# One gather in ten handed to SP: row copies through a block in memory

## The chip, the cores and the metric

The kernel runs on one core of a Trainium2 chip. Its time is the device time of one execution in microseconds (us); beside each median stands what single runs gave. The engines are TensorE (PE, its weight loads PEld), VectorE (DVE), ScalarE (ACT), GpSimd (POOL) and SP, which only issues transfers and waits. A letter q behind an engine (SPq) means its sequencer.

## The reference

Two graph layers over 6250 nodes with 128 features and 106,250 edges sorted by target, cut to what matters here:

```python
# layer 1, per edge: an 8-64-64-128 MLP of the edge weight gives w; xs, xv are up-projected node rows
ss, vv = xs[senders], xv[senders]                       # gather 1: one 512-byte row per edge
msg = segment_sum(products of w, ss, vv and the edge vector, receivers)
x = layernorm(x + msg @ W_out / 16)
# layer 2, per edge
msgs = relu(concat(x[src], x[dst], edge_attr) @ mW1 + mb1) @ mW2 + mb2   # gather 2, on x @ mW1[0:128]
agg = segment_mean(msgs, dst)
x = layernorm(x + layernorm(MLP(concat(x, agg)) + x) * gamma + beta)
```

All arithmetic is in 32-bit floats, apart from parts split exactly into bf16. The change touches only how rows reach the core's memory, in both layers.

## The kernel before

**Tiles and stages.** Edges go in tiles of 128 and groups of 8 tiles (`TPG`), 1024 edges; there are 104 groups (`NG`). Each layer is a loop over the groups. For a group n, slot s = n % 2, SP loads the node numbers (`ids`, 128 x 16), GpSimd gathers the eight tiles of rows with eight indirect transfers of 128 rows of 512 bytes each (L737 from `x_table`, L819 from `src_table`) into `gx[s]`, VectorE multiplies them with TensorE's results (L1859 to L1873 in layer 1, L2132 in layer 2), and TensorE sums them per target node through one-hot matrices (L1270, L1527). ScalarE has the activations. Between the passes of layer 1, finished stretches of nodes are turned into layer 2's tables.

**Order of the work.** It is written out by hand: every engine has its own program and counts on semaphores. `run_steps` peels `head` steps and loops over the rest two by two; all of GpSimd's gathers go through it with a head of 2, SP's `load_edges` with a head of 26, SP's `load_edges2` with a head of 2.

- GpSimd, layer 1 (`gather`): for group n it waits for `ids` of n and for `mid_ready` of n - 2 (VectorE has read `gx[s]`), then issues eight gathers. Layer 2 (`gather2`) does the same with `sums_ready`.
- SP, layer 1 (`load_edges`): for group n it waits until the gathers of n - 2 have landed, loads `ids` (L525), waits for a product of TensorE (`h1_mm`) and issues three transfers of `emb_in` (L531), on which TensorE's MLP (L1217, L1238) waits.
- SP, layer 2 (`load_edges2`): the same wait, `ids` (L615), then `rel_in` (L619), a register load of a window's start (L620), the edge attributes (L623) and the window's rows (L625).
- `hold(eng)` is one increment of a semaphore that nobody waits for, put behind a wait.

GpSimd issues twelve plain transfers (L700) of 64 rows each, of the weights, at the start of the kernel: rows of 4 bytes (`b`), of 256 and 512 (`w`) and of 128 (`w_out`).

Of the kernel before, what the change touches and what calls it, by code (L numbers as in the profile page):

```python
# [36 lines left out]
P = 128  # L37
# [41 lines left out]
OPEN2 = OPEN1 + 4  # L79
OPEN3 = NG - 1  # L80
CONST1, CONST2 = 7, 5
LN_EPS = 1e-5
SQ3 = 3.0 ** 0.5
OUT_SCALE = 1.0 / ((2 * MUL) ** 0.5 * 16.0)
# [59 lines left out]
        step(n, n % slots, n // slots)  # L144


def run_passes(eng, head, step, plan, stop=NG):

    half = BODY // 2
    for n in range(head):
        step(n, n % 2, n // 2)
    if SIDE_LAG * BODY > head:
        with eng.Fori(0, SIDE_LAG - head // BODY) as i:
            for s in range(BODY):
                step(i * BODY + (head + s), s % 2, i * half + (head + s) // 2)
# [30 lines left out]
def gnn_kernel(nc, a, out):  # L188
    with ExitStack() as ctx:
        def sb(name, shape, dt=F32):  # L190
            return ctx.enter_context(nc.sbuf_tensor(name, shape, dt))
# [7 lines left out]
        def dram(name, shape, dt=F32):  # L199
            return nc.dram_tensor(name, shape, dt).ap()  # L200
# [2 lines left out]
        x_table = dram("x_table", [NP, F])  # L203
        src_table = dram("src_table", [NP, F])
        dst_table = dram("dst_table", [NP, F])
        emb_d = [dram(f"emb_d{k}", [NH * NB, HALF], BF16) for k in range(3)]
        rel_d = dram("rel_d", [NG, GROUP], BF16)
        base_i_d = dram("base_i_d", [NG, 1], I32)
# [14 lines left out]
        rhat = sb("rhat", [P, NT, 3])  # L223
        rel = sb("rel", [P, NT])
        dcol = sb("dcol", [P, NT])
        base_sb = sb("base_sb", [1, NG], I32)
        gen_i = sb("gen_i", [1, 1], I32)

        w_up = sb("w_up", [P, F])
# [191 lines left out]
        iota_placed = sem("iota_placed")  # L421

# [25 lines left out]
        out_stored = pair("out_stored")  # L448

        passed = sem("passed")  # L450

        def hold(eng):

            eng.sem_inc(passed, 1)
# [13 lines left out]

        @block.sync
        def _(sp):  # L470

            def load_xt(n, s, r):
                if live(n - 4, NC):
# [44 lines left out]
            def load_edges(n, s, r):  # L518
                if isinstance(n, int) and n % EMB_GROUPS == 0:

                    k = n // EMB_GROUPS
                    sp.wait_ge(emb_stored[k % 2], 48 * last(max(n // 2, 1), 2, k % 2))
                if live(n - 2, NG):
                    sp.wait_ge(gathered[s], 128 * r)
                    sp.dma_start(ids[s][:], a["ids"][bass.ds(n * P, P), :]).then_inc(  # L525
                        ids_loaded[s], 16)
                    sp.wait_ge(h1_mm, n - 1)
                row = 0
                for e in range(3):
                    times = sum(c[0] == e for c in combos)  # L530
                    sp.dma_start(  # L531
                        emb_in[s][row:row + 2 * NB * times, :],
                        along(emb_d[e][bass.ds(n * 2 * NB, 2 * NB), :], 0, times)).then_inc(
                            emb_loaded[s], 16)
                    row += 2 * NB * times
                if isinstance(n, int) and n == 1:
                    sp.wait_ge(rel_ready, 1)
                    sp.dma_start(rel_d, rel_row_b).then_inc(rel_out, 16)
                if isinstance(n, int) and n == N_LATE:
                    sp.wait_ge(zero_set, 3)  # L540
                    for rows in (src_rows, dst_rows):
                        sp.dma_start(rows[:, SPARE:NP // P, :],
                                     x1n[:, SPARE:NP // P, :]).then_inc(rel_out, 16)
                if isinstance(n, int) and n < N_LATE:
                    sp.dma_start(*late_loads[n]).then_inc(late_in, 16)
                if isinstance(n, int) and n % 2 == 1 and 1 <= n // 2 < NE:
                    store_emb(n // 2)
                if isinstance(n, int) and n == HEAD + 1:
                    for k in range(2):
                        sp.wait_ge(emb_stored[k], 48 * last(NE, 2, k))  # L550
            run_steps(sp, NG, 0, HEAD + 2, load_edges)


            def node_phase():
# [57 lines left out]
            def load_edges2(n, s, r):  # L612
                if live(n - 2, NG):
                    sp.wait_ge(gathered2[s], 128 * r)
                    sp.dma_start(ids[s][:], a["ids"][bass.ds(n * P, P), :]).then_inc(  # L615
                        ids2_loaded[s], 16)
                if live(n - 2, NG):
                    sp.wait_ge(rel_spread, n - 1)
                sp.dma_start(rel_in[s][:], rel_d[bass.ds(n, 1), :]).then_inc(rel_loaded[s], 16)  # L619
                base = sp.value_load(base_sb[0:1, bass.ds(n, 1)], min_val=0, max_val=NP - W)  # L620
                if live(n - 2, NG):
                    sp.wait_ge(pre_mm, n - 1)
                sp.dma_start(onehot_t[s][WR:P, :], a["attr_rows"][bass.ds(n, 1), :, :]).then_inc(  # L623
                    pre_loaded[s], 16)
                sp.dma_start(bwin[s][0:WR, :], dst_table[bass.ds(base, WR), :]).then_inc(  # L625
                    pre_loaded[s], 16)
            run_steps(sp, NG, 0, 2, load_edges2)

# [50 lines left out]
        def _(pool):  # L679
# [47 lines left out]
            for s in range(4):  # L727
                pool.wait_ge(xt_stored[s], 16 * last(NC, 4, s))

            def gather(n, s, r):  # L730
# [68 lines left out]
                run_steps(pool, steps, 2, 4, finish)  # L799

            def gathers2(general):
                def gather2(n, s, r):
                    pool.wait_ge(ids2_loaded[s], 16 * r + 16)
                    if live(n - 2, NG):
                        pool.wait_ge(sums_ready, n - 1)
                        hold(pool)
                    if general:
                        for t in range(TPG):
                            pool.indirect_dma_start(
                                out=gb[s][:, t, :], out_offset=None, in_=dst_table,  # L810
                                in_offset=bass.IndirectOffsetOnAxis(
                                    ap=ids[s][:, TPG + t:TPG + t + 1], axis=0),
                            ).then_inc(gathered_b[s], 16)
                        pool.wait_ge(gathered_b[s], 128 * r + 128)
                        hold(pool)
                    final = not general and isinstance(n, int) and n == NG - 1
                    for t in range(LAST_T if final else TPG):
# [5 lines left out]
                run_steps(pool, NG, 0, 2, gather2, peel=2)  # L823

            general = pool.value_load(gen_i[0:1, 0:1], min_val=0, max_val=1)
            with pool.If(general == 1):
# [10 lines left out]
        def _(act):  # L837
# [23 lines left out]
            def stage_xt(n, s, r):  # L861
# [14 lines left out]
                if isinstance(n, int) and n == 7:  # L876
                    act.wait_ge(ranges_out, 48)
                    for dst, src in ((base_all, base_f_d), (span_all, span_d)):
                        act.dma_start(dst, src.rearrange("g h -> (g h)").unsqueeze(0).broadcast_to(
                            [P, NG])).then_inc(ranges_in, 16)  # L880
                    act.dma_start(base_sb[:], base_i_d.rearrange("g h -> (g h)").unsqueeze(
                        0)).then_inc(ranges_in, 16)
                if isinstance(n, int) and n == 6:

# [784 lines left out]
        def _(dve):  # L1669
# [10 lines left out]
            dve.tensor_copy(ps[:, CONST1, 0:W], iota_i[:]).then_inc(iota_placed, 1)  # L1680
# [327 lines left out]
            dve.wait_ge(iota_placed, 1)  # L2008
# [99 lines left out]
            def layer2(general):  # L2108
                if general:
                    dve.wait_ge(tab_ready, NC)  # L2110
                dve.tensor_copy(ps[:, CONST2, 0:W], iota_n[:]).then_inc(iota_placed, 1)
                dve.wait_ge(iota_placed, 2)

                def step(n, s, r, beside=()):
                    o = 1 - s
# [278 lines left out]
```

## Time and profile before

| | |
|---|---|
| time, median of 3 runs | 2204.09 us (2203.71 to 2205.44) |
| the profiled execution: its time, its span | 2203.45 us, 2201.7 us |
| layer 1's gathers, first to last start | 47.7 to 1105.3 us |
| layer 2's gathers, first to last start | 1126.2 to 2181.4 us |
| busy: PE / DVE / ACT / POOL | 1618.3 / 1313.2 / 533.7 / 1602.6 us |
| transfers | 162.31 MB, mean 74 GB/s |

The profiled execution is one run; its instructions carry times from the start of its span. A bracket behind an instruction of a timeline is the time for which its engine did nothing before it, and what ended that: an instruction of another engine, a transfer, or "issue" where nothing recorded did.

### The profile page before, as it was taken

The page shows a single profiled execution, that of the slowest core. Times are in us where ns is not written, and L with a number is a line of the kernel's source. Part 1 is how long each engine was busy: PE and PEld are TensorE (multiplying, and loading weights), DVE is VectorE, ACT ScalarE, POOL GpSimd, SP SyncE. Part 2 cuts the span into 40 slices and gives each one's busy share as a digit, 9 for nine tenths or more (in the row PEclk, how much of TensorE's full clock was granted, in tenths as well). Part 3 has the DMA queues.
Part 4 walks back from the last instruction along what each step waited for, and adds up shares of the span by engine and source line. Part 5 has one row for each costly group of instructions (what it writes and reads, how often), then busy time and mean ns, then how long its engine had stood idle before and what let it go on. Part 6 is the DMA issues. An engine that isn't in the chain of part 4 may idle for free.

```text
span 2201.7 us, 33492 instructions
## 1 busy us (share of the span) xinstructions
PE 1618.3 (74%) x10547; PEld 1365.7 (62%) x10649; DVE 1313.2 (60%) x2086; ACT 533.7 (24%) x670; POOL 1602.6 (73%) x1692
## 2 busy tenths in 40 slices
PE   3888887878888878788765666666677665766676
PEld 3666666767677767677655656555566555655564
DVE  6767776666756666667643434455455455455567
ACT  3233322222221222223222221222222222222222
POOL 4777777777777777777757777777777777777774
PEclk7898999999999999899988787888777888787787
DMA  8333232222223222232222222222222222222221
GB/s 200 83 99 87 80 87 79 68 77 80 73 73 81 69 74 81 68 82 79 82 61 61 62 59 62 59 67 65 58 66 63 62 65 63 62 64 65 67 64 51
DMA packets 156585, 162.31 MB, mean 74 GB/s; under 512 B 62164, under 2 KB 127240, under 8 KB 156384
## 3 DMA queue, kind: packets, MB, share of 16 engines
q0 software_dynamic: 53568, 109.16, 18.9%
q1 hardware_dynamic: 71459, 36.82, 6.1%
q10 hardware_dynamic: 31485, 15.39, 2.6%
q8 instruction: 42, 0.69, 0.1%
q14 instruction: 31, 0.25, 0.0%
HBM read 142.44 MB, written 18.76 MB: 73 GB/s over the span
## 4 chain that ended last, share of the span: by engine, by line
POOL 53%; issue 26%; DVE 7%; DMA 6%; PE 5%; DVEq 1%; ACT 1%; POOLq 1%; SPq 0%; ACTq 0%
POOL gx L819 32%; POOL gx L737 21%; DMA gx<-x_table,ids 5%; DVE mid L1868 2%; PE ps L1270 1%; PE ps L1238 1%; DMA x_table<-mid 1%; DVE mid L1870 1%; DVEq L1829 1%; DVE mid L1873 1%; DVE dot L1865 1%; DMA emb_in<-emb_d 1%; DVE mid L1861 0%; DVE prod L1859 0%; POOLq L140 0%
## 5 line engine op out<-in xcount | busy, mean ns | idle before, releaser
L737 POOL DMA_INDIRECT gx<-x_table,ids x831 | 791.1, 952 | 292.8 <-issue 246.5
L819 POOL DMA_INDIRECT gx<-src_table,ids x831 | 790.6, 951 | 270.2 <-issue 264.7
L1270 PE MATMUL ps<-onehot,mid 128*128 128x128 f32 x3324 | 393.3, 277 | 2.1 <-DVE acc L1833 1.2
L1270 PEld LDWEIGHTS ps<-onehot,mid 128*128 128x128 f32 x3324 | 385.4, 194 | 8.7 <-issue 5.8
L1238 PE MATMUL ps<-w,hid 128*128 128x128 f32 x1664 | 253.2, 317 | 183.5 <-DMA emb_in<-emb_d 118.6
L2132 DVE TENSOR_TENSOR mid<-ps,gx 128x1024 f32<-128x1024 f32 x103 | 126.1, 1224 | 357.6 <-DMA gx<-src_table,ids 356.8
L1496 PEld LDWEIGHTS ps<-bwin,onehot_t 128*128 128x128 f32 x1648 | 301.9, 283 | 58.7 <-issue 58.7
L1496 PE MATMUL ps<-bwin,onehot_t 128*128 128x128 f32 x1648 | 328.4, 380 | 0.0
L1483 PE MATMUL ps<-rel_in,ones_bf 1*128 1x512 bf16 x208 | 78.1, 462 | 327.3 <-DMA rel_in<-rel_d 281.0
L1859 DVE TENSOR_TENSOR prod<-gx,ps 128x768 f32<-128x768 f32 (+1 forms) x105 | 99.2, 945 | 294.3 <-DMA gx<-x_table,ids 294.3
L1238 PEld LDWEIGHTS ps<-w,hid 128*128 128x128 f32 x1664 | 246.3, 230 | 41.4 <-ACT hid L955 38.3
L1807 DVE TENSOR_TENSOR onehot<-ps,rel 128x1024 f32<-128x1024 f32 x208 | 252.9, 1216 | 0.1
L1527 PEld LDWEIGHTS ps<-onehot,hrelu 128*128 128x128 f32 x1632 | 230.7, 224 | 6.6 <-issue 5.3
L1527 PE MATMUL ps<-onehot,hrelu 128*128 128x128 f32 x1632 | 232.8, 304 | 0.0
L1483 PEld LDWEIGHTS ps<-rel_in,ones_bf 1*128 1x128 bf16 x208 | 11.9, 96 | 345.4 <-issue 238.6
L1086 ACT CAST onehot_b<-onehot 128x1024 bf16<-128x1024 f32 x103 | 107.6, 1045 | 420.1 <-DVE onehot L1807 420.1
L1088 ACT ACTIVATE hrelu<-mid 128x1024 f32<-128x1024 f32 x103 | 108.9, 1057 | 374.4 <-DVE mid L2132 365.2
L2120 DVE TENSOR_SCALAR onehot_t<-ps,iota_p 125x1024 f32<-125x1024 f32 x104 | 132.0, 1269 | 96.6 <-PE ps L1483 96.5
L955 ACT ACTIVATE hid<-ps,b 128x512 f32<-128x512 f32 x104 | 71.5, 687 | 483.2 <-PE ps L1230 483.2
L1217 PEld LDWEIGHTS ps<-emb_in,w_all 128*128 128x128 bf16 x104 | 10.2, 98 | 229.4 <-DMA emb_in<-emb_d 172.9
L1833 DVE TENSOR_TENSOR acc<-acc,ps 128x256 f32 x205 | 85.1, 415 | 72.4 <-PE ps L1527 27.8
L1230 PE MATMUL ps<-hid,w 128*128 128x512 f32 x208 | 118.0, 649 | 0.0
(225 smaller groups left out, 1512.8 us busy)
## 6 DMA issues: line engine op xcount, KB each, us to landing
gx<-x_table,ids POOLq DMA_INDIRECT x831, 2.6
gx<-src_table,ids POOLq DMA_INDIRECT x831, 2.5
emb_in<-emb_d SPq DMA_DIRECT2D x208, 48.0 KB
bwin<-dst_table SPq DMA_DIRECT2D x104, 62.5 KB
emb_d<-onehot_t SPq DMA_DIRECT2D x39, 128.0 KB, 2.7
mid<-in_x_t SPq DMA_DIRECT2D x13, 256.0 KB, 5.9
x_table<-mid ACTq DMA_DIRECT2D x13, 256.0 KB, 6.0
ids<-in_ids SPq DMA_DIRECT2D x208, 8.0 KB, 1.6
```

Source lines behind the costliest of these rows:

```text
L737: pool.indirect_dma_start(out=gx[s][:, t, :], out_offset=None, in_=x_table, in_offset=bass.IndirectOffsetOnAxis(ap=ids[s][:, t:t + 1], axi ...
L819: pool.indirect_dma_start(out=gx[s][:, t, :], out_offset=None, in_=src_table, in_offset=bass.IndirectOffsetOnAxis(ap=ids[s][:, t:t + 1], a ...
L1086: act.copy(onehot_b[s][:], onehot[s][:])
L1088: act.activation(hrelu[s][:], sums[s], ACT.Relu).then_inc(relu_done, 1)
L1230: pe.matmul(ps[:, 1, :], w1[:], hid[s][:, 0, :], start=True, stop=True).then_inc(h2_mm, 1)
L1238: mm = pe.matmul(ps[:, 2 + 2 * s + h, t * F:t * F + F], hid[s][:, 1, t * P:t * P + P], w2[:, h, :], start=False, stop=(t == 3))
L1270: mm = pe.matmul(outs[c], mid[s][:, t, c * F:c * F + F], onehot[s][:, t, :], start=(t == 0), stop=(t == stop - 1))
L1496: mm = pe.matmul(ps[:, 2 * o + t // 4, col:col + F], onehot_t[o][:, t * P:t * P + P], bwin[o][:], start=True, stop=True)
L1527: mm = pe.matmul(ps[:, 4, c * W:c * W + W], hrelu[s][:, t, :] if c == 0 else ones_bf[:], onehot[s][:, t, :] if c == 0 else onehot_b[s][:, ...
L1807: return dve.tensor_tensor(onehot[s][:], along(ps[:, bank, 0:W], 1, TPG), along(rel[:, bass.ds(n * TPG, TPG)], 2, W), ALU.is_equal)
L2120: dve.tensor_scalar(onehot_t[s][0:WR, :], ps[0:WR, 6:8, :].rearrange("p b e -> p (b e)"), iota_p[0:WR, 0:1], None, ALU.is_equal).then_inc( ...
L2132: add = dve.tensor_tensor(sums[o], pre, gx[o][:], ALU.add)
```

## The change

In some groups the eighth tile is no longer gathered by GpSimd. Its 128 rows are copied one at a time by SP, each with a transfer of its own from the table to a block `row_d` of 128 rows in memory, and GpSimd brings the block in with one plain transfer. SP spreads the copies over the steps of a cycle: cycle 10 in layer 1, from group 26 on (7 cycles; steps 1 to 9 copy 15 rows each, the last one 8), and cycle 12 in layer 2, from group 2 on (8 cycles; steps 1 to 11, 12 rows each, the last one 8). The group at a cycle's end is the one with the copied tile. In step 0 SP loads the 128 node numbers of that tile (4 bytes each, 64 apart in memory) into a row; in each copying step it loads that step's numbers into registers. At the end of the last step it waits until all rows have landed.

A new helper `run_cycles` takes the place of `run_steps` for these four programs: a peeled head (26 groups in layer 1, also for GpSimd, and 2 in layer 2), a loop whose body is one whole cycle, and the rest peeled. `base_sb` becomes a row of a larger tile that also holds the 128 node numbers, and one semaphore of VectorE (`iota_placed`) is replaced by another one's counts.

```diff
+ROW_HEAD1, ROW_CYCLE1 = HEAD + 2, 10
+ROW_HEAD2, ROW_CYCLE2 = 2, 12
+ROWS_STEP = 16 * P + 16
+ROWS_DONE1 = (NG - ROW_HEAD1) // ROW_CYCLE1 * ROWS_STEP
...
+def run_cycles(eng, head, step, cycle):
+    for n in range(head):
+        step(n, n % 2, n // 2, None)
+    cycles = (NG - head) // cycle
+    with eng.Fori(0, cycles) as i:
+        for s in range(cycle):
+            step(i * cycle + (head + s), s % 2, i * (cycle // 2) + (head + s) // 2, (i, s))
+    for n in range(head + cycles * cycle, NG):
+        step(n, n % 2, n // 2, None)
...
+        row_d = dram("row_d", [P, F])
...
+            def load_row_ids(n):
+                sp.dma_start(row_ids, a["ids"][bass.ds(n * P, P), TPG - 1:TPG].rearrange(
+                    "p t -> t p"), allow_slow_non_contiguous=True).then_inc(rows_in, 16)
+
+            def fetch_rows(at, cycle, table, done):
+                i, s = at
+                count = -(-P // (cycle - 1))
+                first, end = (s - 1) * count, min(P, s * count)
+                if s == 1:
+                    sp.wait_ge(rows_in, i * ROWS_STEP + (done + 16))
+                    hold(sp)
+                _, nodes = nc.values_load_multi_w_load_instructions(
+                    row_ids[:, first:end], engines=[mybir.EngineType.SP], min_val=0,
+                    max_val=NP - 1, skip_runtime_bounds_check_because="node numbers")
+                for j, node in enumerate(nodes):
+                    sp.dma_start(row_d[first + j:first + j + 1, :],
+                                 table[bass.ds(node, 1), :]).then_inc(rows_in, 16)
+                if s == cycle - 1:
+                    sp.wait_ge(rows_in, i * ROWS_STEP + (done + ROWS_STEP))
+                    hold(sp)
...
                 if live(n - 2, NG):
                     sp.wait_ge(gathered[s], 128 * r)
+                    if at:
+                        hold(sp)
                     sp.dma_start(ids[s][:], a["ids"][bass.ds(n * P, P), :]).then_inc(
                         ids_loaded[s], 16)
+                    if at and at[1] == 0:
+                        load_row_ids(n + ROW_CYCLE1 - 1)
                     sp.wait_ge(h1_mm, n - 1)
+                    if at:
+                        hold(sp)
...
+                if at and at[1]:
+                    fetch_rows(at, ROW_CYCLE1, x_table, 0)
-            run_steps(sp, NG, 0, HEAD + 2, load_edges)
+            run_cycles(sp, ROW_HEAD1, load_edges, ROW_CYCLE1)
...
-                for t in range(LAST_T if final else TPG):
+                tiles = TPG - 1 if at and at[1] == ROW_CYCLE1 - 1 else TPG
+                for t in range(LAST_T if final else tiles):
...
+                if tiles < TPG:
+                    pool.wait_ge(rows_in, at[0] * ROWS_STEP + ROWS_STEP)
+                    hold(pool)
+                    pool.dma_start(gx[s][:, TPG - 1, :], row_d).then_inc(gathered[s], 16)
-            run_steps(pool, NG, 0, 2, gather, peel=2)
+            run_cycles(pool, ROW_HEAD1, gather, ROW_CYCLE1)
```

Layer 2's `load_edges2` and `gather2` get the same edits, with `src_table`, `ROW_CYCLE2` and one more `hold` of SP.

## Rows read from the trace of the kernel before

**Rows 1.** The page: busy us (share of the span) x instructions of each engine.
```profile
PE 1618.3 (74%) x10547; PEld 1365.7 (62%) x10649; DVE 1313.2 (60%) x2086; ACT 533.7 (24%) x670; POOL 1602.6 (73%) x1692
```
**Rows 2.** The page: the chain that ended last, shares of the span by engine.
```profile
POOL 53%; issue 26%; DVE 7%; DMA 6%; PE 5%; DVEq 1%; ACT 1%; POOLq 1%; SPq 0%; ACTq 0%
```
**Rows 3.** GpSimd's groups (busy us, mean ns, idle us before, what ended it); landing (us).
```profile
L737 POOL DMA_INDIRECT gx<-x_table,ids x831 | 791.1, 952 | 292.8 <-issue 246.5 <-DMA x_table<-mid 25.2 <-DVE mid L1873 20.8
L819 POOL DMA_INDIRECT gx<-src_table,ids x831 | 790.6, 951 | 270.2 <-issue 264.7 <-DMA src_table<-hid 4.6 <-DVE mid L2132 0.9
...
gx<-x_table,ids POOLq DMA_INDIRECT x831, 2.6
```
**Rows 4.** GpSimd's timeline in layer 1: start us, us, instruction.
```profile
708.30 0.94 POOL L737 DMA_INDIRECT gx<-x_table,ids  x1 [0.30 <-issue]
709.55 0.94 POOL L737 DMA_INDIRECT gx<-x_table,ids  x1 [0.30 <-issue]
...
715.79 0.94 POOL L737 DMA_INDIRECT gx<-x_table,ids  x1 [0.30 <-DVE mid L1873]
...
719.54 0.94 POOL L737 DMA_INDIRECT gx<-x_table,ids  x1 [0.30 <-issue]
```
**Rows 5.** GpSimd's timeline in layer 1, two gathers after a longer gap.
```profile
620.94 0.94 POOL L737 DMA_INDIRECT gx<-x_table,ids  x1 [2.68 <-issue]
...
762.50 0.94 POOL L737 DMA_INDIRECT gx<-x_table,ids  x1 [2.08 <-issue]
```
**Rows 6.** GpSimd's groups: its plain transfers.
```profile
L700 POOL DMA_DIRECT2D b<-in_mlp_b x4 | 2.6, 658 | 0.0
L700 POOL DMA_DIRECT2D w<-in_mlp_w x4 | 2.4, 600 | 0.0
L700 POOL DMA_DIRECT2D w_out<-in_w_out x4 | 2.1, 545 | 0.0
```
**Rows 7.** SP's waits: for what, us in total, times, longest us.
```profile
SPq L615 <- DMA gx<-src_table,ids: 721.2, 102, 8.9
SPq L525 <- DMA gx<-x_table,ids: 662.5, 99, 10.9
```
**Rows 8.** Timeline of all engines in layer 1, one step.
```profile
710.96 0.95 DVE L1859 TENSOR_TENSOR prod<-gx,ps 128x768 f32<-128x768 f32 x1 [2.32 <-DMA gx<-x_table,ids]
711.05 0.34 SPq L525 DMA_DIRECT2D ids<-in_ids  x1
711.79 2.38 SPq L531 DMA_DIRECT2D emb_in<-emb_d  x3
...
715.11 0.41 DVE L1873 TENSOR_TENSOR mid<-ps,dot 128x256 f32<-128x256 f32 x1
...
717.06 3.46 PE L1238 MATMUL ps<-w,hid 128*128 128x128 f32 x16 [1.76 <-DMA emb_in<-emb_d]
...
721.00 0.95 DVE L1859 TENSOR_TENSOR prod<-gx,ps 128x768 f32<-128x768 f32 x1 [3.93 <-DMA gx<-x_table,ids]
721.06 0.34 SPq L525 DMA_DIRECT2D ids<-in_ids  x1
```
**Rows 9.** Timeline of SP in layer 2, one step and the next one's start.
```profile
1501.50 0.36 SPq L615 DMA_DIRECT2D ids<-in_ids  x1
...
1503.35 0.28 SPq L623 DMA_DIRECT2D onehot_t<-in_attr_rows  x1
1503.82 0.26 SPq L625 DMA_DIRECT2D bwin<-dst_table  x1
1511.41 0.36 SPq L615 DMA_DIRECT2D ids<-in_ids  x1
```
**Rows 10.** Instructions of three lines: duration ns min/median/max, first and last start us.
```profile
L619 SPq DMA_DIRECT2D rel_in<-rel_d x104: 227/231/300, 1127.5 to 2165.9; - x104
...
L620 SPq TENSOR_LOAD <-base_sb x104: 440/449/550, 1127.9 to 2166.2; - x104
...
L454 POOLq EVENT_SEMAPHORE  x204: 17/17/4365, 67.8 to 2166.9; - x102
```

More of the change, by code:

```diff
@@ L225, in gnn_kernel @@
         dcol = sb("dcol", [P, NT])
-        base_sb = sb("base_sb", [1, NG], I32)
+        base_rows = sb("base_rows", [64, P], I32)
+        base_sb, row_ids = base_rows[0:1, 0:NG], base_rows[32:33, :]
         gen_i = sb("gen_i", [1, 1], I32)
@@ L420, in gnn_kernel @@
         range_step = sem("range_step")
-        iota_placed = sem("iota_placed")
         side2_cnt, side2_means, side2_zstep, side2_stored = (
@@ L450, in gnn_kernel @@
         passed = sem("passed")
+        rows_in = sem("rows_in")
         def hold(eng):
@@ L516, in _, with load_edges @@
             assert len(late_loads) == N_LATE < HEAD - 3
-            def load_edges(n, s, r):
-                if isinstance(n, int) and n % EMB_GROUPS == 0:
+            def load_edges(n, s, r, at):
+                if isinstance(n, int) and n < ROW_HEAD1 and n % EMB_GROUPS == 0:
                     k = n // EMB_GROUPS
@@ L611, in _, with load_edges2 @@
                 sp.wait_ge(side_stored, 32 * EARLY + 1)
-            def load_edges2(n, s, r):
+            def load_edges2(n, s, r, at):
                 if live(n - 2, NG):
                     sp.wait_ge(gathered2[s], 128 * r)
+                    if at:
+                        hold(sp)
                     sp.dma_start(ids[s][:], a["ids"][bass.ds(n * P, P), :]).then_inc(
                         ids2_loaded[s], 16)
+                if at and at[1] == 0:
+                    load_row_ids(n + ROW_CYCLE2 - 1)
                 if live(n - 2, NG):
                     sp.wait_ge(rel_spread, n - 1)
+                    if at:
+                        hold(sp)
                 sp.dma_start(rel_in[s][:], rel_d[bass.ds(n, 1), :]).then_inc(rel_loaded[s], 16)
@@ L622, in load_edges2 @@
                     sp.wait_ge(pre_mm, n - 1)
+                    if at:
+                        hold(sp)
                 sp.dma_start(onehot_t[s][WR:P, :], a["attr_rows"][bass.ds(n, 1), :, :]).then_inc(
@@ L626, in load_edges2 @@
                     pre_loaded[s], 16)
-            run_steps(sp, NG, 0, 2, load_edges2)
+                if at and at[1]:
+                    fetch_rows(at, ROW_CYCLE2, src_table, ROWS_DONE1)
+            run_cycles(sp, ROW_HEAD2, load_edges2, ROW_CYCLE2)
             def last_phase():
@@ L728, in _, with gather @@
                 pool.wait_ge(xt_stored[s], 16 * last(NC, 4, s))
-            def gather(n, s, r):
+            def gather(n, s, r, at):
                 pool.wait_ge(ids_loaded[s], 16 * r + 16)
@@ L801, in gathers2, with gather2 @@
             def gathers2(general):
-                def gather2(n, s, r):
+                def gather2(n, s, r, at):
                     pool.wait_ge(ids2_loaded[s], 16 * r + 16)
@@ L816, in gather2 @@
                     final = not general and isinstance(n, int) and n == NG - 1
-                    for t in range(LAST_T if final else TPG):
+                    tiles = TPG - 1 if at and at[1] == ROW_CYCLE2 - 1 else TPG
+                    for t in range(LAST_T if final else tiles):
                         late = final and t >= HALF_T
@@ L822, in gather2 @@
                         ).then_inc(gathered_b[s] if late else gathered2[s], 16)
-                run_steps(pool, NG, 0, 2, gather2, peel=2)
+                    if tiles < TPG:
+                        pool.wait_ge(rows_in, at[0] * ROWS_STEP + (ROWS_DONE1 + ROWS_STEP))
+                        hold(pool)
+                        pool.dma_start(gx[s][:, TPG - 1, :], row_d).then_inc(gathered2[s], 16)
+                run_cycles(pool, ROW_HEAD2, gather2, ROW_CYCLE2)
             general = pool.value_load(gen_i[0:1, 0:1], min_val=0, max_val=1)
@@ L880, in stage_xt @@
                             [P, NG])).then_inc(ranges_in, 16)
-                    act.dma_start(base_sb[:], base_i_d.rearrange("g h -> (g h)").unsqueeze(
+                    act.dma_start(base_sb, base_i_d.rearrange("g h -> (g h)").unsqueeze(
                         0)).then_inc(ranges_in, 16)
@@ L1679, in _ @@
             dve.tensor_copy(iota_p[:], part_i[:, 0:1])
-            dve.tensor_copy(ps[:, CONST1, 0:W], iota_i[:]).then_inc(iota_placed, 1)
+            dve.tensor_copy(ps[:, CONST1, 0:W], iota_i[:])
             dve.tensor_scalar(part_i[:, 1:2], part_i[:, 0:1], NB - 1, None,
@@ L2006, in rest_phase @@
                 dve.tensor_copy(rest_tab[2][:, 1:2, :], quad(ps[:, 4, 0:F])).then_inc(x1t_kept, 1)
-            dve.wait_ge(iota_placed, 1)
+            dve.wait_ge(consts, 1)
             dve.wait_ge(acc_cleared, 2)
@@ L2110, in layer2 @@
                     dve.wait_ge(tab_ready, NC)
-                dve.tensor_copy(ps[:, CONST2, 0:W], iota_n[:]).then_inc(iota_placed, 1)
-                dve.wait_ge(iota_placed, 2)
+                dve.tensor_copy(ps[:, CONST2, 0:W], iota_n[:]).then_inc(consts, 1)
+                dve.wait_ge(consts, 2)
                 def step(n, s, r, beside=()):
```

## The prediction

> **What bounds the kernel now.** I read the page's head first: of a span of 2201.7 us GpSimd is busy 1602.6 us, as long as TensorE (1618.3), and VectorE 1313.2 [rows 1]. Busy time alone does not say which of two full engines binds, so the chain of waits comes next: 53% of it is GpSimd's own work and 26% "issue", TensorE has 5% and VectorE 7% [rows 2]. GpSimd's groups say what that is: 831 gathers of 952 ns in layer 1 and 831 of 951 ns in layer 2, with 292.8 and 270.2 us of idle time in front of them that nearly all reads "issue", so nothing else was being waited for [rows 3]. The timeline shows the beat: from 709.55 to 719.54 lie the eight gathers of one group, 9.99 us, so one gather takes GpSimd 1.249 us: 0.94 of work and 0.30 of issue [rows 4]. The gather at 715.79 is the one marked as released by VectorE, three before the group's first at 719.54: GpSimd's sequencer meets a wait that far ahead of the work it guards. 208 groups at that beat are 2,076 of the 2,202 us. What matters to the end is GpSimd's time per gather, and everything that could make GpSimd wait.
>
> The beat has one flaw. At 620.94 and 762.50 the gap is 2.68 and 2.08 us instead of 0.30, 142 us (14 groups, 112 gathers, seven passes of the two-group loop) apart [rows 5]. Over a layer: 292.8 - 25.2 (the start) - 831 x 0.30 leaves 18 us in layer 1 and 270.2 - 4.6 - 249 leaves 17 us in layer 2 [rows 3]. At 1.8 us each, fourteen of them are 25 of these 35 us. They have no releaser in the profile.
>
> SP, which loads indices and small operands, is mostly idle: it waited 662.5 us in 99 waits for gathers in layer 1 and 721.2 us in 102 in layer 2, 6.7 and 7.1 us per group [rows 7]. That idle time is what the change spends.
>
> **What it removes.** The loops cover 104 - 26 = 78 groups in layer 1, in 78 // 10 = 7 cycles, and 102 in layer 2, in 102 // 12 = 8 cycles. One gather goes per cycle, 15 in all: 15 x 1.249 = 18.7 us of GpSimd.
>
> **What it adds on GpSimd.** 15 plain transfers of 128 rows of 512 bytes. Before, GpSimd issues plain ones only at the start: twelve of 64 rows each, busy 2.6 + 2.4 + 2.1 = 7.1 us, 0.59 each, and those of 4-byte rows (658 ns) are no shorter than those of 256 and 512 bytes (600) or of 128 (545) [rows 6]: the bytes hardly count. The lower bound for 128 rows is that 0.59, if the price is per transfer; if it goes by rows it is 2 x 0.59 = 1.18, and with 0.30 of issue on top 1.48, more than the gather it replaces. I take 0.8, nearer the lower end: the twelve are the only rows of that kind, and they lie without a gap between them. The gain is 15 x (1.249 - 0.8) = 6.7 us; the bounds make it +9.9 and -3.5. The two new waits in front cost GpSimd nothing while SP is on time: they are met three gathers ahead of the work [rows 4]. The other bookkeeping on GpSimd (longer loop bodies, the peeled head of 26 groups) hides behind the same lead.
>
> **What it adds on SP.** Per cycle: one load of 128 node numbers, then 128 row copies, 15 per group in layer 1 (and 8 in the last) and 11 or 12 in layer 2 (12 and 8), and one register load of as many values ahead of each batch. A one-row transfer issues in 231 ns [rows 10]. The register and move work in front of a transfer with an address from a register is what lies between the end of the one at 1503.35 and the start at 1503.82: 0.19 us [rows 9]. So 0.42 us a row. A register load took 449 ns for one value [rows 10]; no row shows one of 15. As one instruction it is at least 0.45; as 15 separate ones 6.7 us. The call takes the whole slice at once, which I read as one instruction, so I take the near end, 0.45, and keep the far one.
>
> Layer 1, one step of SP: indices at 711.05 to the end of the third transfer of `emb_in` at 714.17 is 3.1 us, 0.2 ahead of it for its registers, and 0.1 for the added semaphore increments (17 ns the instruction [rows 10]): 3.4. Then 15 x 0.42 = 6.3 and 0.45: 10.15 us, where the beat gives 10.01 (711.05 to 721.06) [rows 8]. SP falls 0.15 us behind per group, eight groups long: 1.2 us. What that meets: VectorE finished with a buffer at 715.52 and GpSimd's next gathers into it began at 719.54, 4.0 us later [rows 4, 8]; the gathers land 2.6 us after issue [rows 3], which fixes which group is which (708.30 + 2.6 is the product at 710.96 [rows 4, 8]). In front of VectorE, TensorE's product, which had waited for `emb_in`, ended 717.06 + 3.46 = 720.52 and VectorE used it at 721.00, 0.5 later [rows 8]. So SP may be 4.5 us late before GpSimd feels it. The last step of a cycle has 8 rows and waits for their landing (some 2.6): 3.4 + 3.4 + 0.45 + 2.6 = 9.9; the first one has no rows and regains more than 5 us, less 1 us for the load of node numbers. Each cycle thus starts afresh.
>
> Layer 2: indices at 1501.50 to the end at 1504.08 is 2.6, with 0.3 more as above 2.9; 12 x 0.42 + 0.45 = 5.5; together 8.4 us of 10. Indices issued at 1511.41 are there some 2 us on, and their gathers start 7 us or so later [rows 9]. Nothing is late.
>
> For that register load the Trainium skill (Runtime: NRT & Kernel Launch, Instruction fetch mechanics) gives about 200 ns per register, in bulk too. By it the load of 15 is, as an estimate, 0.45 + 14 x 0.2 = 3.25 us, the step 12.95 and the kernel at some 2,330 us (rival 4's case); the trace agrees with 449 ns for the first register and shows no second.
>
> **The sum.** The other edits (one semaphore fewer on VectorE, the table of node numbers in one tile) touch nothing on the chain: 0. The profiled execution took 2203.45 us with its span of 2201.7; 2203.45 - 6.7 = 2196.7, and the median of the three is 0.64 above it: 2197.4 us, -0.3%.
>
> **Rivals.** (1) SP becomes the bound in layer 1. Place: the fetch behind `emb_in`. The step has room up to 10.0 + 4.5 / 8 = 10.55 us; from there 0.1 us more per step costs 0.8 us a cycle and 5.6 us in seven. At 10.55 + 0.12 the gain is gone, at 10.75 the kernel is slower. The estimate is 10.15, so 0.6 us decides: 0.04 us a row or a register. With 0.1 us per further register the load is 1.85, the step 11.55, the loss 7 x (8 x 1.55 - 4.5) = 55 us and the time 2,252. With separate loads (6.7) it is 16.4, 7 x (8 x 6.4 - 4.5) = 327 us, 2,524. For it: the margin is thin, and a transfer from memory to memory has no row here (several-descriptor ones took up to 0.75 us of SP, 711.79 [rows 8]). Against: single instructions, single descriptors. (2) The plain transfer costs what a gather costs, or SP's lateness eats most of the gain: 2,200 to 2,208. Generating the description of 128 rows may be all of the 0.94 us. (3) The 2 us stalls belong to the loop's passes, not to the number of gathers. Seven passes of the old loop and 112 gathers are the same thing, so the trace cannot tell. The changed loops have 7 and 8 passes, so one stall each would remain of seven each: 12 x 1.8 = 21 us more gained, 2,176. Against it: nothing else in the profile happens at a pass, and the branch is hidden by the lead. (4) The batch load reads its values one by one, each further one at half the price of a first one (0.22 us): the load is 3.5, the step 13.2, the loss 7 x (8 x 3.2 - 4.5) = 148 us, 2,345. For and against it nothing but the one-value load of 449 ns [rows 10] can be set.
>
> **Numbers.** My forecast (gain of 4.4 to 11 us, 2,193 to 2,199.7) 0.50; stalls gone 0.08; rival 2 0.17; SP late 0.18; as late as in (4) or worse 0.07. About 0.2%, 4.4 us, is what a measurement of this kernel tells from no change. So faster 0.58, same 0.17, slower 0.25. The range leaves out the stalls' case (0.08) and the worse half of late SP (0.12): 2,185 to 2,240; the likeliest case's own is 2,193 to 2,200.
>
> **What the profile of after would show.** On GpSimd 824 and 823 gathers, and 7 and 8 plain transfers, with their length: 0.5 to 0.8 right, 0.94 and more rival 2. On SP, row copies 0.42 us apart and one register load per batch: its length decides between forecast and rivals 1 and 4. In layer 1 GpSimd's idle time named by a wait for VectorE, or VectorE's for TensorE behind `emb_in`, growing from the second group of a cycle to the ninth, is rival 1. Gaps of 2 us in GpSimd: seven per layer right, one per layer rival 3. The prediction is wrong if SP's wait for gathers in layer 1 is gone.

## The result, and the profile after

The changed kernel takes 2775.86 us (median of four, 2775.56 to 2776.65) where the kernel before took 2204.77 on the same chip (four runs, 2203.71 to 2206.25): a ratio of 1.259, interval 1.2568 to 1.2612, 571 us slower. The prediction was 2197.4 us, in a range that ended at 2240. What was handed over is less than the title says: one group in ten or twelve gave up one of its eight gathers, 15 of 1,662 in all.

The page of the changed kernel, first the busy times, then code fetches (queue 14: packets, MB, share; there were 31 packets before), then the chain by engine:

```profile
PE 1770.4 (64%) x10649; PEld 1474.4 (53%) x10649; DVE 1324.6 (48%) x2086; ACT 535.0 (19%) x670; POOL 1594.4 (57%) x1692
...
q14 instruction: 136, 1.11, 0.1%
...
SPq 64%; issue 18%; DMA 5%; DVE 4%; PE 4%; POOL 4%; ACT 0%; DVEq 0%; ACTq 0%; POOLq 0%
```

GpSimd does a little less work than in [rows 1], in a span 572 us longer. The chain, GpSimd's with 53% in [rows 2], is now SP's with 64%; its line L506, the row copies, holds 39% of the span, and L502, the register loads, 10%. TensorE is busy 152 us longer (its mean granted clock was 0.78, against 0.86 before), but has 4% of the chain, so this is not what the kernel waits for.

GpSimd's groups (busy us, mean ns, idle before it, what ended it), then SP's waits for gathers:

```profile
L797 POOL DMA_INDIRECT gx<-x_table,ids x824 | 783.7, 951 | 670.2 <-DMA ids<-in_ids 377.0 <-issue 245.0 <-DVE mid L1942 25.6
L884 POOL DMA_INDIRECT gx<-src_table,ids x823 | 781.0, 949 | 461.8 <-issue 240.7 <-DMA ids<-in_ids 215.9 <-DMA src_table<-hid 4.6
...
L891 POOL DMA_DIRECT2D gx<-row_d x8 | 4.7, 589 | 1.2 <-DMA row_d<-src_table 1.1
L804 POOL DMA_DIRECT2D gx<-row_d x7 | 4.0, 577 | 8.8 <-DMA row_d<-x_table 8.8
```
```profile
SPq L568 <- DMA gx<-x_table,ids: 195.8, 27, 10.7
SPq L666 <- DMA gx<-src_table,ids: 31.7, 4, 8.3
```

Against [rows 3] the gathers are as long as before, and land as soon (within 0.1 us), so the traffic of the 1,920 row copies did not slow them; but GpSimd waited 377 + 216 = 593 us for node numbers, which SP loads. Against [rows 7] SP's waits for gathers on these lines have gone from 99 to 27 in layer 1 and from 102 to 4 in layer 2 (plus a few at an added `hold`), and none of them lies in a cycle: wherever SP has rows to copy it is behind, and everybody else waits for it. VectorE also waits 466 us for TensorE in layer 1 (L1930; 3.8 before), and TensorE for `emb_in`, but what stops GpSimd is the missing node numbers, and hardly ever VectorE (25.6 us, against 20.8 before).

One step of layer 1 (timeline, all engines):

```profile
486.68 0.35 SPq L568 DMA_DIRECT2D ids<-in_ids  x1
487.31 2.47 SPq L578 DMA_DIRECT2D emb_in<-emb_d  x3
...
493.59 10.49 SPq L506 DMA_DIRECT2D row_d<-x_table  x15
...
500.86 0.94 POOL L797 DMA_INDIRECT gx<-x_table,ids  x1 [0.30 <-issue]
...
504.36 0.36 SPq L568 DMA_DIRECT2D ids<-in_ids  x1
505.01 2.50 SPq L578 DMA_DIRECT2D emb_in<-emb_d  x3
506.93 0.94 POOL L797 DMA_INDIRECT gx<-x_table,ids  x1 [5.13 <-DMA ids<-in_ids]
```

From one `ids` to the next SP needs 17.68 us, where GpSimd's beat is 10.0 [rows 4]. 3.1 of it are the old work, 3.8 lie between the end of `emb_in` (489.78) and the first copy (493.59), and 10.49 are the fifteen copies. GpSimd ends its group at 501.80 and stands still until the node numbers of the next one land.

The two new kinds of instruction of SP (ns min/median/max, first and last start): the register loads in layer 1, in its second and its first copying step of a cycle, and in layer 2; then the copies of both layers.

```profile
L502 SPq TENSOR_LOAD <-base_rows x62: 1056/3583/3948, 332.1 to 1395.1; - x62
...
L502 SPq TENSOR_LOAD <-base_rows x1: 3587/3587/3587, 489.8 to 489.8; - x1
...
L502 SPq TENSOR_LOAD <-base_rows x1: 1732/1732/1732, 474.3 to 474.3; - x1
...
L502 SPq TENSOR_LOAD <-base_rows x88: 777/1001/1021, 1534.2 to 2681.2; - x88
...
L506 SPq DMA_DIRECT2D row_d<-src_table x1024: 492/492/1492, 1535.3 to 2687.9; - x171
...
L506 SPq DMA_DIRECT2D row_d<-x_table x896: 492/492/1352, 318.5 to 1402.2; - x180
```

A copy takes 492 ns, 0.675 us from start to start, against the 231 ns of [rows 10]: the trace lists it as 16 pieces of 32 bytes, where `rel_in` is one piece of 2,048. A load is one instruction, as foreseen, but fifteen numbers take 3.59 us, or half of that where the batch begins at a multiple of 16 bytes (steps 1 and 5: byte 0 and byte 240); layer 2's twelve numbers begin at multiples of 48 bytes and take 1.0 us. So six of the eight steps with fifteen rows last 17.2 to 17.7 us, and the two with the short loads 15.5 and 16.1.

The end of a cycle in layer 2: SP's branch (start to start), SP's and GpSimd's timelines.

```profile
L157 SPq COMPARE_BRANCH  x1: 58/58/58, 1667.1 to 1667.1; - x1
...
L157 SPq FUSED_REGOPS  x1: 69/69/69, 1669.6 to 1669.6; - x1
```
```profile
1660.30 5.25 SPq L506 DMA_DIRECT2D row_d<-src_table  x8
1672.06 0.38 SPq L666 DMA_DIRECT2D ids<-in_ids  x1
```
```profile
1667.57 0.58 POOL L891 DMA_DIRECT2D gx<-row_d  x1
1674.69 0.97 POOL L884 DMA_INDIRECT gx<-src_table,ids  x1 [6.53 <-DMA ids<-in_ids]
1677.88 0.94 POOL L884 DMA_INDIRECT gx<-src_table,ids  x1 [2.21 <-issue]
```

6.5 us pass between SP's last copy and the next `ids`: 1.4 until the rows have landed, then the jump back: 2.5 us of nothing behind the branch and some 2 more right before the transfer; the few instructions between them take the rest. The Trainium skill (Runtime: NRT & Kernel Launch, Instruction fetch mechanics) says that a taken branch to code outside the pages at hand waits for a fetch of it; the trace agrees, with these 2.5 us where the two-group loop had 0.24, and with the code packets that went from 31 to 136.

The books of the changed kernel: block transfers of layer 1 follow each other at 156.9 us (462.98 to 1404.57 in six cycles), of layer 2 at 146.1 us (1667.57 to 2690.54 in seven), against 100 and 120 us at the old beat: 7 x 57 + 8 x 26 = 607 us. The old loop also had its 2 us gaps [rows 5], 1.3 us for 10 groups and 1.5 for 12, so some 21 of these 607 us are no loss, and some 10 are gained by the blocks: 576 us. Measured by layer, first to last gather, it is 1443 - 1058 = 385 and 1243 - 1055 = 188 us.

### The profile page after: what moved, and what is told of

Its sections match the earlier page's. It is cut to its first block, busy times and chain, and to the rows that moved or that the text cites. A ratio compares the mean times of both kernels' runs of the same rounds, so it can differ in the third digit from the quotient of the medians.

```text
span 2774.2 us, 39525 instructions
## 1 busy us (share of the span) xinstructions
PE 1770.4 (64%) x10649; PEld 1474.4 (53%) x10649; DVE 1324.6 (48%) x2086; ACT 535.0 (19%) x670; POOL 1594.4 (57%) x1692
## 4 chain that ended last, share of the span: by engine, by line
SPq 64%; issue 18%; DMA 5%; DVE 4%; PE 4%; POOL 4%; ACT 0%; DVEq 0%; ACTq 0%; POOLq 0%
SPq L506 39%; SPq L502 10%; SPq L578 6%; POOL gx L797 2%; DMA gx<-x_table,ids 2%; SPq L675 2%; POOL gx L884 2%; SPq L666 1%; SPq L680 1%; PE ps L1339 1%; SPq L568 1%; SPq L682 1%; SPq L674 1%; PE ps L1565 1%; PE ps L1307 1%
## 5 line engine op out<-in xcount | busy, mean ns | idle before, releaser
L1339 PE MATMUL ps<-onehot,mid 128*128 128x128 f32 x3324 | 404.4, 282 | 2.1 <-DVE acc L1902 1.2
L1339 PEld LDWEIGHTS ps<-onehot,mid 128*128 128x128 f32 x3324 | 398.9, 199 | 9.0 <-issue 5.9
L1552 PE MATMUL ps<-rel_in,ones_bf 1*128 1x512 bf16 x208 | 94.2, 548 | 474.8 <-DMA rel_in<-rel_d 450.1
L1565 PEld LDWEIGHTS ps<-bwin,onehot_t 128*128 128x128 f32 x1648 | 333.4, 309 | 74.1 <-issue 74.1
L1565 PE MATMUL ps<-bwin,onehot_t 128*128 128x128 f32 x1648 | 360.2, 407 | 0.0
L1286 PE MATMUL ps<-emb_in,w_all 128*128 128x512 bf16 x104 | 53.7, 516 | 470.8 <-DMA emb_in<-emb_d 337.7
L1307 PEld LDWEIGHTS ps<-w,hid 128*128 128x128 f32 x1664 | 305.6, 276 | 37.3 <-ACT hid L1024 31.3
L1307 PE MATMUL ps<-w,hid 128*128 128x128 f32 x1664 | 309.6, 364 | 15.8 <-ACT hid L1024 15.7
L1930 DVE TENSOR_TENSOR mid<-ps,gx 128x512 f32<-128x512 f32 (+1 forms) x105 | 71.7, 683 | 510.6 <-PE ps L1307 465.9
L1024 ACT ACTIVATE hid<-ps,b 128x512 f32<-128x512 f32 x104 | 71.4, 687 | 519.5 <-PE ps L1299 519.5
L1030 ACT ACTIVATE hid<-ps,b 128x512 f32<-128x512 f32 x104 | 71.3, 685 | 445.6 <-PE ps L1286 445.5
```

What stands on the lines that cost most here:

```text
L1307: mm = pe.matmul(ps[:, 2 + 2 * s + h, t * F:t * F + F], hid[s][:, 1, t * P:t * P + P], w2[:, h, :], start=False, stop=(t == 3))
L1339: mm = pe.matmul(outs[c], mid[s][:, t, c * F:c * F + F], onehot[s][:, t, :], start=(t == 0), stop=(t == stop - 1))
L1565: mm = pe.matmul(ps[:, 2 * o + t // 4, col:col + F], onehot_t[o][:, t * P:t * P + P], bwin[o][:], start=True, stop=True)
```

## The experiments

Edits are shown against the changed kernel. Ratios are to the kernel before on the same chip; the chips differ (its median was 2204.8, 2206.1, 2205.4 and, for the first four versions, 2211.9 us), so versions measured on different chips are compared by their ratios.

**Taking SP's row work apart**

`e1_block_only` (and `ROWS_STEP` to match):
```diff
-                _, nodes = nc.values_load_multi_w_load_instructions(...)
-                for j, node in enumerate(nodes):
-                    sp.dma_start(row_d[first + j:first + j + 1, :],
-                                 table[bass.ds(node, 1), :]).then_inc(rows_in, 16)
+                if s == 1:
+                    sp.dma_start(row_d, table[0:P, :]).then_inc(rows_in, 16)
```


> Leaves out the register loads and the 128 row copies of each cycle: one copy of the table's first 128 rows fills the block instead, so the tile that comes through the block holds other nodes' rows. What stays is the change on GpSimd: 15 gathers replaced by 15 plain transfers of the block, and the long loop bodies of GpSimd. Theory (SP's step is the bound, GpSimd's part is a gain): a plain transfer is 0.57 to 0.60 us busy and takes some 0.65 us of GpSimd where a gather takes 1.25, so 15 x 0.6 = 9 us less than before, 2196 us. Rival A (GpSimd's new part costs the time: its waits, the landing of the block, its longer loop): at or above 2205 us, up to 2776. Rival B (the 2 us gaps belong to passes of the loop): about 2174 us.

`e2_loads_only` is the same with the register loads left in.

> As the block alone, but with the register loads of every step kept (the values are not used; the tile holds other nodes' rows). Theory (the parts of SP's step add up, and only what goes past the beat of 10 us costs): 3.4 + 3.6 = 7.0 us in layer 1 and 2.9 + 1.0 = 3.9 in layer 2, both under 10, so the same 2196 us as with the block alone. Rival (the unexpected 3.6 us load is the culprit by itself): clearly above 2205 us, in layer 1 only.

`e3_copies_only`:
```diff
-                _, nodes = nc.values_load_multi_w_load_instructions(...)
-                for j, node in enumerate(nodes):
+                for j in range(end - first):
...
-                                 table[bass.ds(node, 1), :]).then_inc(rows_in, 16)
+                                 table[bass.ds(i * P + (first + j), 1), :]).then_inc(rows_in, 16)
```


> The 128 row copies of a cycle are kept, but from row numbers worked out from the loop's counter, without the register loads (the tile holds other nodes' rows). Theory (parts add up): a cycle of layer 1 loses 8 x 3.6 to 1.8 us of loads, 29 us, of its 156, and lasts 127 against a beat of 100; a cycle of layer 2 loses 12 us of 146 and lasts 134 against 120. So 7 x 27 + 8 x 14 = 301 us above 2196, about 2490 us. Rival (loads are the culprit): about 2196 us. Rival (not SP's issue time but the traffic of 1920 small transfers through memory holds up the gathers): about 2776 us, since that traffic is all there.

`e4_sbuf_block`:
```diff
-        row_d = dram("row_d", [P, F])
+        row_d = sb("row_d", [P, F])[:]
```


> The whole change, with the block in the core's own memory (128 partitions x 512 bytes) instead of in HBM. Between two places in HBM each row went out as 16 pieces of 32 bytes at 0.675 us a row; into one partition it should go as one piece, as rel_in does in 0.23 us, so 0.42 us a row. Theory (pieces per transfer set its issue time, SP's step sets the kernel's): a cycle of layer 1 lasts 156 - 128 x 0.255 = 124 us against 100, a cycle of layer 2 113 against 120, so 7 x 24 = 167 us above 2196, about 2365 us. Rival (a row's price is that of an address from a register, whatever the pieces): 2776 us, unchanged.

| | median us | ratio | interval |
|---|---|---|---|
| the block alone | 2196.23 | 0.9927 | 0.9913 to 0.994 |
| loads without copies | 2196.01 | 0.9930 | 0.9917 to 0.9944 |
| copies without loads | 2506.72 | 1.1337 | 1.1316 to 1.1357 |
| all, block in the core's memory | 2342.01 | 1.0592 | 1.0572 to 1.0611 |

Loads of 3.6 us cost nothing when no copies stand behind them, and 0.125 of the kernel before's time when they do (1.259 less the third row's 1.134), some 277 us: what counts is the sum of the step against the beat. Copies alone are over it, loads alone are not, and GpSimd's part of the change is a gain. Without the loads 2490 us were expected and 2507 measured; had the traffic of the copies been to blame, it would have stayed at 2776. With the block in the core's memory 2365 were expected and 2342 measured, where the rival had 2776: a cycle of layer 1 lasted 121 us and not 124, and the 100 us it was set against leave out the 2 us gaps. The block alone shows its price, on GpSimd's timeline in layer 1:

```profile
412.24 0.94 POOL L793 DMA_INDIRECT gx<-x_table,ids  x1 [0.30 <-issue]
413.19 0.61 POOL L800 DMA_DIRECT2D gx<-row_d  x1
414.10 0.98 POOL L793 DMA_INDIRECT gx<-x_table,ids  x1 [0.30 <-issue]
```

No pause stands before a plain transfer: gather, block and next gather begin within 1.86 us instead of 2.50 [rows 4], so a block saves 0.64 us, fifteen of them 9.6. Measured were 15.7; what else there is comes below.

With the block in the core's memory a copy is one piece (the trace says 1 x 512 bytes) at 0.411 us start to start; layer 2's step is then under the beat, and GpSimd waits for node numbers only in layer 1. First the copies of the kernel without register loads, still between two places in memory; then those of the kernel with its block in the core's memory; then the latter's groups of GpSimd:

```profile
L503 SPq DMA_DIRECT2D row_d<-x_table x896: 492/492/1062, 315.1 to 1222.7; - x180
```
```profile
L506 SPq DMA_DIRECT2D row_d<-x_table x896: 224/225/318, 324.3 to 1157.1; - x180
```
```profile
L797 POOL DMA_INDIRECT gx<-x_table,ids x824 | 786.2, 954 | 432.1 <-issue 249.8 <-DMA ids<-in_ids 120.4 <-DVE mid L1942 33.5
L884 POOL DMA_INDIRECT gx<-src_table,ids x823 | 785.0, 954 | 269.8 <-issue 264.0 <-DMA src_table<-hid 4.6 <-DVE mid L2201 0.9
```

A copy between places in memory costs the same 492 ns where no node numbers are loaded, and 225 ns where it ends in the core's memory: the loaded addresses are not the price. Whether it is the 16 pieces or the place where the copy ends is not shown, as both changed at once. The number of pieces alone does not give a price: `bwin`, 125 pieces of 512 bytes into the core's memory, takes SP 0.26 us [rows 9]. Nor do the bytes: the block filled by one copy between places in memory, 16 pieces of 4,096 bytes, took 0.55 to 0.58 us.

**Where a batch begins**

`e9_aligned_loads` (and a guard for the empty batch):
```diff
-                count = -(-P // (cycle - 1))
+                count = 16 if cycle == ROW_CYCLE1 else -(-P // (cycle - 1))
```


> The change as it is, but in layer 1 the rows go in eight batches of 16 numbers (64 bytes, each batch at a multiple of 64) and the ninth step has none; as many copies as before. In the changed kernel a load of 15 numbers took 3.59 us where it began off a multiple of 16 bytes and 1.75 to 1.91 us where it began on one (steps 1 and 5). Theory (the start decides): 8 x 1.8 = 14.4 us of loads a cycle instead of 26.4, 12 us x 7 = 84 us less: 2692 us. Rival (it is the number of registers): 2776 us or more.

2678.21 us, a ratio of 1.2142 (1.2122 to 1.2163), 99 us less than the change at the kernel before's 2205, where 84 were expected. The loads of layer 1, sixteen numbers each:

```profile
L503 SPq TENSOR_LOAD <-base_rows x55: 1331/1485/1497, 332.0 to 1285.3; - x55
```

Sixteen numbers in 1.49 us against fifteen in 3.59: the start decides, and one number more does not cost more. That sixteen are also faster than the fifteen that begin on a multiple of 16 bytes (1.75 and 1.91) stays unexplained. A cycle has 11.8 us of loads instead of 26.3, 14.5 x 7 = 101 us.

**The shape of the loops**

`e5_cycles_only`: the calls of `fetch_rows` and `load_row_ids` left out, `tiles = TPG` in both gathers.

> Only the new shape of the four programs: peeled heads and loop bodies of 10 and 12 groups, all eight tiles gathered by GpSimd as before, SP without any row work. The block alone came out 15.7 us under the kernel before (ratio 0.9927), where 15 replaced gathers at 0.64 us each make 9.6. Theory: GpSimd's branches were hidden anyway, so no change, a ratio of 1.000 (0.998 to 1.002). Rival: the longer bodies are worth the missing 6 us: a ratio of 0.997.

2202.63 us, ratio 0.9986 (0.9977 to 0.9995): some 3 us less, half of the 6 us that the block alone had beyond its 9.6; the rest is within the intervals. It is not in GpSimd's pauses: its group of layer 2 reads

```profile
L876 POOL DMA_INDIRECT gx<-src_table,ids x831 | 791.0, 952 | 270.2 <-issue 265.5 <-DMA src_table<-hid 4.6
```

the same 270.2 us of idle time as [rows 3], with loops of twelve groups instead of two. So the 2 us gaps of [rows 5] stay all seven, and do not belong to passes of the loop. They come every 112 transfers, in the changed kernel too, where the 2.21 us at 1677.88 above are the gap behind the 113th transfer of layer 2, the block counted with the gathers. The first gather began at 44.3 us here and 47.7 before, but over all these profiles it moves between 44.0 and 50.8, so this is no proof of where the 3 us are from. Nor does a long loop body make a long jump by itself: without the row work SP's branch is followed by 0.24 us of nothing, and there are 39 code packets. It takes the 128 copies in the body.

**Steps that fit**

`e6_cycle18` (run twice; the second as `e6_again`):
```diff
-ROW_HEAD1, ROW_CYCLE1 = HEAD + 2, 10
-ROW_HEAD2, ROW_CYCLE2 = 2, 12
+ROW_HEAD1, ROW_CYCLE1 = HEAD + 2, 18
+ROW_HEAD2, ROW_CYCLE2 = 2, 18
```


> The change as it is, with cycles of 18 groups in both layers: 8 rows a step instead of 15 and 12, each load of 8 numbers starting at a multiple of 32 bytes, 4 + 5 = 9 blocks in all. Theory (SP's step against the beat of 10 us decides): layer 1 3.4 + 1.07 + 8 x 0.675 = 9.9 us, layer 2 2.9 + 0.8 + 5.4 = 9.1 us, both within the beat; 9 x 0.64 = 5.8 us gained, a ratio of 0.997 (and 0.994 if the longer bodies bring 6 us too). The 4.5 us of the jump back at a cycle's end fall on the step without rows and cost nothing. Rival (the jump, or SP's last wait for the landing, costs GpSimd time): above 1.000. At 0.1 us more per step in layer 1 nothing is lost yet, since the last step of a cycle has no rows.

> The change with cycles of 18, unaltered, as a yardstick on the same chip: 0.9956 (0.9944 to 0.9968) as before.

`e7_sbuf_cycle12`: the block as in `e4_sbuf_block`, and `ROW_CYCLE1` 12 instead of 10.

> The block in the core's own memory and cycles of 12 groups in both layers: 12 rows a step, loads of 12 numbers at multiples of 48 bytes, 6 + 8 = 14 blocks. Theory: layer 1 3.4 + 1.0 + 12 x 0.42 = 9.4 us, layer 2 2.9 + 1.0 + 5.0 = 8.9 us, both under the beat: 14 x 0.64 = 9.0 us gained, a ratio of 0.996 (0.993 with the 6 us that the block alone had on top). Rival (a plain transfer within the core's memory takes GpSimd longer, or lateness at the jump remains): 0.998 or above.

`e10_wait_after_jump`, against the one before it (one more load of node numbers ahead of layer 1's loop keeps every awaited value above zero):
```diff
+            def load_row_ids(n, i, done):
+                sp.wait_ge(rows_in, i * ROWS_STEP + done)
+                hold(sp)
...
-                if s == cycle - 1:
-                    sp.wait_ge(rows_in, i * ROWS_STEP + (done + ROWS_STEP))
-                    hold(sp)
```


> As the version with the block in the core's memory and cycles of 12, with two edits: the block's tile is placed behind all others, so the addresses of the other tiles are those of the kernel before, and SP waits for the landing of the rows at the start of the next cycle, behind the jump, instead of ahead of it. The earlier version lost 1 to 1.6 us once a cycle in layer 1, at the group behind the jump, and its first gather began at 50.1 us where the others began at 44 to 47. Theory: the waits behind the jump vanish (some 4 us) and the start is at 44 to 47 again: a ratio of 0.9945 (0.993 to 0.996), level with or ahead of the cycles of 18 (0.9956). Rival (the late start is chance, and the losses come from the jump alone): 0.9977 as before.

| | blocks | median us | ratio | interval |
|---|---|---|---|---|
| cycles of 18 | 9 | 2196.65 | 0.9956 | 0.9944 to 0.9968 |
| cycles of 18, again | 9 | 2195.09 | 0.9953 | 0.9939 to 0.9966 |
| block in the core's memory, cycles of 12 | 14 | 2201.14 | 0.9977 | 0.9968 to 0.9987 |
| wait behind the jump | 14 | 2196.00 | 0.9960 | 0.9946 to 0.9973 |

With cycles of 18 the very idea of the change is 0.45% faster than the kernel before: 9 x 0.64 + 3 = 8.8 us by the numbers above, 9.7 and 10.3 measured. In its trace GpSimd waits for SP no longer than its usual 0.30 us:

```profile
L798 POOL DMA_INDIRECT gx<-x_table,ids x827 | 791.9, 958 | 286.4 <-issue 247.6 <-DMA x_table<-mid 22.0 <-DVE mid L1943 13.7
L885 POOL DMA_INDIRECT gx<-src_table,ids x826 | 786.2, 952 | 269.5 <-issue 263.6 <-DMA src_table<-hid 4.6 <-DMA ids<-in_ids 1.2
```

Fourteen blocks should have brought 12 us and brought 5 and 9. Part of it is a late group behind the jump in layer 1, in four cycles of six (3.6 us beyond the usual pauses) and, with the wait moved, in three (3.9 us); this is GpSimd's timeline there, first of cycles of 12, then with the wait moved, and SP's ahead of the latter:

```profile
571.87 0.95 POOL L797 DMA_INDIRECT gx<-x_table,ids  x1 [1.59 <-DVE mid L1942]
```
```profile
567.45 0.94 POOL L798 DMA_INDIRECT gx<-x_table,ids  x1 [2.00 <-DVE mid L1943]
```
```profile
544.91 1.45 SPq L508 DMA_DIRECT2D row_d<-x_table  x4
549.63 0.38 SPq L567 DMA_DIRECT2D ids<-in_ids  x1
551.87 0.61 SPq L494 DMA_DIRECT2D base_rows<-in_ids  x1
```

The expectation failed there: no landing is waited for between the last copy and `ids`, and 3.3 us pass all the same, with 1.5 us more of nothing behind `ids`. The jump alone is enough. The late operands reach GpSimd through TensorE and VectorE, which had waited for `emb_in`. The other part of that expectation came out, the first gather beginning at 46.4 us instead of 50.1 with the tile placed last; whether the place is the cause is open. A start some 3 us late would be most of what else is missing in the first of the two. The steps of layer 1 were also tighter than worked out: twelve numbers took 1.26 us there and not 1.0 as in layer 2, from the same starts. No run explains this.

```profile
L502 SPq TENSOR_LOAD <-base_rows x66: 1036/1260/1829, 321.7 to 1035.2; - x66
```

This makes 3.4 + 1.26 + 12 x 0.411 = 9.6 us of 10. Letting SP bring in the block as well, which would take the 0.6 us of each off GpSimd, was not tried.

## Why the prediction was wrong

**What bounds the kernel**: right. GpSimd's beat of 1.249 us a gather set the time, and taking 15 gathers off it is worth 9.6 us where SP keeps up. **The plain transfer**: 0.59 busy was the lower bound and is the measured length; as no pause stands in front of it, a block saves 0.64 instead of the 0.45 I took.

**SP's step in layer 1**, put at 10.15 us, is the step that failed; it is 17.2 to 17.7 in six of eight cases. Its mechanism, rival 1, was named with its threshold (slower from 10.75 us on), and given 0.18; two of the three terms of the sum were mis-sized:

- the row copy, 0.42 us by the one-piece `rel_in` of [rows 10], is 0.675: 10.1 us a step instead of 6.3. I had written that a transfer from memory to memory had no row here, and that several-descriptor ones took up to 0.75 us, and then took "single descriptors" as given. With the block in the core's memory the 0.42 came out, at 0.411. (The row at 711.79 gives 0.79 us each for three.)
- the register load, 0.45 us, is 3.59 in most steps, halfway between the bounds of 0.45 and 6.7; rival 4's 3.5 had it. The estimate from the Trainium skill (Runtime: NRT & Kernel Launch, Instruction fetch mechanics), 3.25 us, is near that too, but not to the 1.75 to 1.9 us of the same fifteen numbers; and the 449 ns of a single one are over twice its 200, so "agrees" was too much said. What moves the price is where the batch begins: the same fifteen numbers take 1.75 to 1.9 us from a multiple of 16 bytes on, sixteen 1.49, twelve 1.0 to 1.26.
- the old work, 3.4 us: right.

**The path to GpSimd** was another one for most of the loss. Rival 1 had SP's lateness arrive through `emb_in`, TensorE and VectorE, and its sign was to be GpSimd's wait for VectorE. With steps 7 us over the beat the node numbers themselves are late, and 377 us of GpSimd's idle time in layer 1 end with them, against 25.6 with VectorE. The forecast path shows behind the jump, in a group that already has its node numbers:

```profile
482.13 0.94 POOL L797 DMA_INDIRECT gx<-x_table,ids  x1 [4.44 <-DVE mid L1942]
```

The other sign came as named: in the cycles of layer 1 SP waits for no gather at all.

**SP's step in layer 2**, put at 8.4 us and called not late, is 12.2 to 12.7: the copy again (8.1 instead of 5.0) and the load (1.0 instead of 0.45). No rival covered layer 2; it cost 188 us of the 571.

**Each cycle starts afresh**: wrong once the step exceeds the beat by this much. The step without rows lasts 5.6 us in layer 1 and so regains 4.4, of 57; and the jump back, which I had at nothing, costs SP 3.7 us a cycle in layer 1 and 4.3 in layer 2. The landing of the rows, put at 2.6 us, is 1.3 to 1.4.

**The arithmetic of the loss** can be held against `e4_sbuf_block`, which is rival 4's case with the 0.42 us copy (its steps were 13.1 to 13.6 us in six of eight cases, where 13.2 were worked out). The formula gave 148 us; that version took 146 us more than the block alone on the same chip. Part of this is luck: the other two steps were 11.6 and 11.9 us, which makes up for the jump that was left out. **The slack** of 4.5 us was not measured by itself. **The 2 us gaps**: seven per layer, as the forecast had it and against rival 3, which was given 0.08. **The other edits**: 0 taken, some 3 us of gain measured for the loops' shape.

**The range and the chances**: the bounds of the step's own terms (16.4 us with separate loads) gave 2,524 us, and a copy at the 0.75 us that I had in hand, in place of 0.23, would have added 15 x 0.52 = 7.8 us per step and some 440 us. These were left out of the range with the worse half of late SP, 0.12 in all, and that chance rested on the code reading like single instructions and single pieces, not on rows.

## What to carry to other kernels

Idle time of an issuing engine is a budget per step, not in total: add up one step of its sequencer in full, from rows of the very kind of transfer, and compare it with the beat; beyond the beat each 0.1 us is paid once per step by everyone. Where the sum comes within a microsecond of the beat and two of its terms have no row, take fewer per step first (here 8 rows instead of 15) and spend the room later. A price for a transfer "of one row" holds only for the same pair of memories: look at where it ends and at the pieces that it goes out in. And count the instructions of a loop body as well as its steps, as the jump back over a long one is part of some step's sum.

## What the runs showed of the hardware

- A transfer of one 512-byte row from memory to memory went out as 16 pieces of 32 bytes and took SP 492 ns to issue; into one partition of the core's memory it was one piece and 225 ns. 128 such rows in one copy between places in memory, 16 pieces again, took 553 to 577 ns; 125 pieces of 512 bytes into the core's memory took 0.26 us.
- A register load of many numbers out of the core's memory depends on where it begins: 15 numbers took 3.59 us off and 1.75 to 1.91 us on a multiple of 16 bytes, 16 numbers at multiples of 64 bytes 1.49 us, 12 at multiples of 48 bytes 1.0 us in layer 2 and 1.26 in layer 1, one number 0.45 us.
- A plain transfer of 128 rows issued by GpSimd is 0.59 us, as long as one of 64 rows, and without the 0.30 us pause that stands before every gather.
- GpSimd paused for some 2 us once in 112 transfers, gathers and plain ones counted alike, whatever the loop around them: in each of these kernels first behind the 113th transfer of a layer and then every 112, seven times per layer.
- SP's jump back over a body with 128 row copies left it 2.5 us without an instruction behind the branch, and in the changed kernel 1.2 to 2.0 us more a few instructions on; over bodies of 2, 10 and 12 groups without the copies it was 0.24 us.
